# A two-layer graph kernel: layer 1's root products move from the middle into the edge turns, with two row buffers and paired scatter-adds

## The chip, the cores and the metric

The kernel runs on one core of one Trainium2 chip. Its metric is the device time of that core in microseconds (us), the median over runs. Time before: 5291.99 us, the median of 3 runs (5284.34 to 5294.64).

## What is computed

The reference chains two layers over a graph of 6250 nodes with 256 features and 200000 edges, sorted by destination. Cut to what matters:

```python
x = x + L0_gnn(layernorm(x))       # segment_sum(x[src] * weight, dst) @ W
x = x + L0_ffn(layernorm(x))       # two experts chosen for all rows, layer norm
# L1_gnn, on hn = layernorm(x), with seg = dst * 8 + edge_type:
sums = segment_sum(hn[src], seg);  cnt = segment_sum(ones, seg)
mean = sums / maximum(cnt, 1)
out  = einsum('nri,rio->no', mean, W) + hn @ W_root + bias
x = x + relu(out)
x = x + L1_ffn(layernorm(x))       # per row the two best of 8 experts, weighted
```

The term that moves is `hn @ W_root`.

## The kernel before

Nodes lie in 50 tiles of 128 rows (`NT`, padded to 6400 rows), two tiles to a batch, so 25 batches (`NB`). Edges lie in 392 groups of 512 (`NG`), eight groups to a turn (`RINGS`), so 49 turns. Everything is fp32. Each engine has its own program; they meet at named semaphores. The program has five stretches.

1. **Layer 0's edges** (to about 2100 us). GpSimd (POOL) gathers rows of `table0` by an indirect DMA, 128 rows each, four to a group (`pool_gather`, L295). TensorE (PE) multiplies each group by a one-hot matrix (`pe_turn`, L461), and VectorE (DVE) adds the product into `acc`. Between the turns run the "inverse turns" (`inverse_turn_dve`, `inverse_turn_pe`), which find for each edge one over the count of its destination and type. Each needs a row of 4096 destinations broadcast to all partitions, loaded by SyncE (SP) at L482. The four inverse turns of 49 that can't be made here are left for later.
2. **The middle** (about 2126 to 2930 us), a loop over the batches. `experts_part`, `first_products` (L1100) and `second_products` (L1111) are the feed-forward layer. `make_x2` on DVE gives the new rows `X` and their normed form `hn`. PE transposes `hn` (L1050), ScalarE (ACT) copies it to `hnT`, and `table_products` multiplies it by the matrices of the eight edge types, `Wrel`, in products 512 columns wide (L1127). ACT copies each to `Y` and SP stores it into `table1`. After the four products of a tile, two more matmuls (L1133) multiply `hnT` by the root matrix, the last 256 columns of `Wrel`. DVE adds the bias to them and starts `acc` (`start_sums`, L1635).
3. **The rest of the inverse turns** (about 2930 to 3005 us), `inverse_rest`. SP loads the row of the next turn into `dst_rest`, which is one buffer laid over `S1`, the one-hot matrices of layer 1. It waits for `rows_free`, which DVE raises at the end of each turn. Meanwhile ACT issues the loads of all 16 expert matrices, 512 KB each (L931, L932), and POOL the first turn of gathers of layer 1.
4. **Layer 1's edges** (about 3005 to 4946 us), again `pool_gather`, `pe_turn` and `dve_turn`. The ring holds eight groups: POOL gathers the group that is eight ahead as soon as PE has used its buffer. After three lead turns, `all_turns` puts the second feed-forward layer between the groups: `turns_of_pass` lists for each engine what it does at which group of six turns, which serve three batches a, c and b. A batch's `chain` begins with `norm` on DVE. That waits for the stored rows `x2in`, which SP loads back (L847), applies relu, adds, and takes statistics. Then come `make_q`, PE's transposes of `q` and the gates. The buffer `q` is the same as `hn` and `x2in`. Of each pass, batches a and c go densely through all 8 experts (`hidden`, L1159, and `output`, L1170). Batch b is routed: its rows are only listed for their two experts.
5. **The tail and the routed pass** (about 4946 to 5280 us). The last two batches are finished, then 24 tiles of 256 listed rows pass through their experts. POOL gathers rows of `q_dram` (L719) six tiles ahead (`LEAD`) and adds the results into `out` by indirect scatter-adds of 128 rows (L725), two to a tile. Each scatter-add waits until the one before it has landed (`added_out`). PE does transposes, first products (L1289) and second products (L1302).

## Time and profile before

| | us |
|---|---|
| median of 3 runs | 5291.99 |
| lowest, highest | 5284.34, 5294.64 |
| the profiled execution, its own time | 5281.7 |
| its span, first to last instruction | 5279.9 |

| engine | busy us | share of the span |
|---|---|---|
| PE (TensorE) | 3861.6 | 73% |
| POOL (GpSimd) | 3163.9 | 60% |
| DVE (VectorE) | 2425.7 | 46% |
| ACT (ScalarE) | 1506.3 | 29% |

The shares are averages over five stretches with different limits, so each stretch has to be read by itself. "Busy" leaves out waits and the instructions that only steer. The mean granted clock of TensorE is 0.860 of full speed.

### The profile page before, as it was taken

To read this page: it belongs to the slowest core of one execution; us is meant where nothing else is said; L and a number is where in the kernel's file an instruction comes from. 1 tells how busy PE (TensorE), PEld (TensorE's weight loads), DVE (VectorE), ACT (ScalarE), POOL (GpSimd) and SP (SyncE) were. 2 spreads that over 40 slices of the span, in tenths; PEclk is the share of its full clock that TensorE was granted. 3 is DMA by queue.
4 is the path that set the end of the run, shared out by engine and by line. 5 is a ranking of instruction groups with operands and counts; after the bars stand their busy time and mean duration, and the time that the engine had idled before them with its cause. 6 is when DMAs were issued, how large, how long until landed. Compare 5 with 4: busy or idle time off the path is not lost.

```text
span 5279.9 us, 73268 instructions
## 1 busy us (share of the span) xinstructions
PE 3861.6 (73%) x16470; PEld 3019.0 (57%) x16471; DVE 2425.7 (46%) x8619; ACT 1506.3 (29%) x3776; POOL 3163.9 (60%) x3309
## 2 busy tenths in 40 slices
PE   2555565556555554899999478898898989888886
PEld 1434444444444433566666257777777777777675
DVE  6455555555555555222222445454455454454421
ACT  3433343434333433222222012122122122122221
POOL 5777777777777773000000377777777777777344
PEclk9777777777766776999999689999999999999898
DMA  6344444444444443111111534434434344343233
GB/s 201 113 129 129 136 129 128 120 137 128 128 136 123 129 124 93 68 75 72 72 72 76 179 109 118 116 114 116 117 115 118 112 118 116 115 117 116 57 56 44
DMA packets 250544, 589.69 MB, mean 112 GB/s; under 512 B 60345, under 2 KB 113091, under 8 KB 243750
## 3 DMA queue, kind: packets, MB, share of 16 engines
q0 software_dynamic: 159744, 423.83, 28.5%
q1 hardware_dynamic: 70376, 139.85, 7.2%
q10 hardware_dynamic: 20000, 21.50, 1.2%
q8 instruction: 126, 2.06, 0.2%
q14 instruction: 298, 2.44, 0.2%
HBM read 499.61 MB, written 85.34 MB: 111 GB/s over the span
## 4 chain that ended last, share of the span: by engine, by line
PE 35%; POOL 22%; issue 18%; DVE 9%; DMA 7%; DVEq 6%; ACT 3%; ACTq 0%; POOLq 0%; SPq 0%
POOL G L295 22%; PE bank L461 10%; PE bank L1127 7%; PE bank L1170 4%; DMA out_dram<-G,S 3%; PE bank L1111 3%; PE bank L1100 3%; PE bank L1159 3%; DMA G<-table,idx_slot 2%; DVE acc L364 1%; ACT G L315 1%; PE bank L1050 1%; DVE S L332 1%; PE bank L1063 1%; DVE dst_hot L544 1%
## 5 line engine op out<-in xcount | busy, mean ns | idle before, releaser
L295 POOL DMA_INDIRECT G<-table,idx_slot x3136 | 2992.1, 954 | 1054.0 <-issue 971.1
L461 PE MATMUL bank<-G,S 128*128 128x264 f32 (+1 forms) x6272 | 1740.6, 434 | 502.6 <-ACT G L315 232.2
L461 PEld LDWEIGHTS bank<-G,S 128*128 128x128 f32 x6272 | 1331.8, 216 | 820.7 <-ACT G L315 280.0
L315 ACT ACTIVATE G<-G,edge_val 128x256 f32<-128x256 f32 x1568 | 665.9, 496 | 0.5 <-issue 0.5
L364 DVE SCALAR_TENSOR_TENSOR acc<-bank,marks_t,acc 128x264 f32 (+1 forms) x784 | 382.0, 487 | 589.6 <-PE bank L461 338.6
L710 POOL TENSOR_TENSOR ln_rs<-ln_ve,minus_half 128x2 f32<-128x2 f32 x50 | 34.8, 696 | 822.5 <-DVE ln_ve L1614 822.5
L1170 PE MATMUL bank<-wx,qh 128*128 128x256 f32 x2048 | 483.9, 391 | 5.0 <-DVE acc L1749 4.2
L1159 PE MATMUL bank<-qT,wx 128*128 128x256 f32 x2048 | 471.1, 384 | 0.0
L560 PE MATMUL bank<-inv_win,dst_hot 128*128 128x24 bf16 x1568 | 110.5, 186 | 489.9 <-DVE dst_hot L544 482.2
L335 DVE TENSOR_SCALAR S<-iota,lane_t,val_t 128x128 f32<-128x128 f32 x1568 | 440.5, 359 | 11.3 <-issue 3.8
L1170 PEld LDWEIGHTS bank<-wx,qh 128*128 128x128 f32 x2048 | 400.0, 197 | 65.3 <-issue 8.1
L1159 PEld LDWEIGHTS bank<-qT,wx 128*128 128x128 f32 x2048 | 394.8, 193 | 56.2 <-issue 0.3
L941 ACT ACTIVATE qh<-bank,b1e 128x256 f32<-128x256 f32 x512 | 213.3, 471 | 660.1 <-PE bank L1159 660.0
L560 PEld LDWEIGHTS bank<-inv_win,dst_hot 128*128 128x128 bf16 x1568 | 72.2, 107 | 545.1 <-DVE dst_hot L544 545.1
L332 DVE TENSOR_SCALAR S<-iota,lane_t 128x128 f32<-128x128 f32 x1568 | 352.1, 304 | 0.0
L1127 PE MATMUL bank<-Wrel,hnT 128*128 128x512 f32 x800 | 351.6, 592 | 0.7 <-ACT hnT L913 0.7
L1749 DVE SCALAR_TENSOR_TENSOR acc<-bank,cwS,acc 128x256 f32 (+1 forms) x256 | 112.1, 480 | 457.1 <-PE bank L1170 449.4
L312 ACT CAST idx_slot<-idx 128x4 int32 x392 | 72.4, 194 | 777.9 <-DMA G<-table,idx_slot 693.6
L1127 PEld LDWEIGHTS bank<-Wrel,hnT 128*128 128x128 f32 x800 | 151.9, 190 | 170.9 <-issue 167.4
L919 ACT COPY Y<-bank 128x512 f32<-128x512 f32 x200 | 117.3, 587 | 425.1 <-PE bank L1127 425.1
L312 ACT CAST idx_slot<-src_n 128x4 int32 x392 | 73.6, 188 | 563.4 <-DMA G<-table,idx_slot 563.2
L1600 DVE TENSOR_TENSOR wide_S<-bank,wx 128x512 f32<-128x512 f32 x25 | 17.3, 692 | 393.8 <-PE bank L1111 393.8
(286 smaller groups left out, 3388.3 us busy)
## 6 DMA issues: line engine op xcount, KB each, us to landing
table<-Y SPq DMA_DIRECT2D x200, 256.0 KB, 2.0
G<-table,idx_slot POOLq DMA_INDIRECT x3136
wx<-dst_dram SPq DMA_DIRECT2D x45, 1024.0 KB
wx<-in_W ACTq DMA_DIRECT2D x16, 512.0 KB, 15.4
wx<-in_x SPq DMA_DIRECT2D x5, 1280.0 KB, 13.4
table<-acc SPq DMA_DIRECT2D x5, 1280.0 KB, 10.3
x_dram<-wx SPq DMA_DIRECT2D x25, 256.0 KB, 2.2
dst_hot<-x_dram SPq DMA_DIRECT2D x25, 256.0 KB, 2.9
```

What stands on the lines that cost most here:

```text
L295: pool.indirect_dma_start(G[:, k, j, 0:D], None, table[:, :], bass.IndirectOffsetOnAxis(ap=idx_slot[:, k, j:j + 1], axis=0),).then_inc(gat ...
L315: last = nc.scalar.activation(G0[:, k, j, 0:D], G0[:, k, j, 0:D], ACT.Copy, scale=edge_val[:, bass.ds(g * 4 + j, 1)])
L332: hot = nc.vector.tensor_scalar(S[:, slot[0], j, :], iota[:, :], lane[:, c + j:c + j + 1], None, ALU.is_equal)
L335: hot = nc.vector.tensor_scalar(S[:, slot[0], j, :], iota[:, :], lane[:, c + j:c + j + 1], val[:, c + j:c + j + 1], ALU.is_equal, ALU.mult)
L364: v.scalar_tensor_tensor(out=acc_rows(lo), in0=ps[:, 0:width], scalar=marks_t[:, k, 0:1], in1=acc_rows(lo), op0=ALU.mult, op1=ALU.add).the ...
L461: mm = pe.matmul(bank[k % BANKS][:, 0:width], S[:, k % HOTS, j, :], G[:, k, j, 0:width], start=(j == 0), stop=(j == 3))
L560: mm = pe.matmul(ps[:, c * 3 * R:(c + 1) * 3 * R], dst_hot[:, slot, c * P:(c + 1) * P], rhs, start=True, stop=True)
L941: gelu = nc.scalar.activation(qh[:, e % 2, f, :], bank[4 + u][:, v * TOK:(v + 1) * TOK], ACT.Gelu, bias=b1e[:, e, f:f + 1])
L1100: mm = pe.matmul(bank[1 + u % 2][:, v * TOK:(v + 1) * TOK], Wsel1[:, n, k, f * P:(f + 1) * P], h0T[:, k, :], start=(k == 0), stop=(k == KD ...
L1127: mm = pe.matmul(bank[4 + r % 2][:, :], hnT[:, k, t * P:(t + 1) * P], Wrel[:, k, r * 2 * D:(r + 1) * 2 * D], start=(k == 0), stop=(k == KD ...
L1159: mm = pe.matmul(bank[4 + u][:, v * TOK:(v + 1) * TOK], W1e[:, e, k, f * P:(f + 1) * P], qT[:, side, k, :], start=(k == 0), stop=(k == KD ...
L1170: mm = pe.matmul(bank[6][:, t * D:(t + 1) * D], qh[:, e % 2, f, t * P:(t + 1) * P], W2e[:, e, f, :], start=(f == 0), stop=(f == KF - 1))
```

## The change

There are three parts.

**The root products.** The middle no longer multiplies by the root matrix. SP stores each batch's `hnT` in a DRAM tensor `hnT_dram` instead, and DVE starts `acc` with the bias alone. In layer 1, SP loads `hnT` back into the `q` buffer once `q` has been stored. PE multiplies it by `Wroot` into bank 7 (`root`) at a group chosen in `turns_of_pass`, and only then does SP load the rows `x2in` into the same buffer. `norm` first adds bank 7 to `acc`. The two halves of `Wroot` are loaded when the lead turns are done.

**Two row buffers.** `dst_rest` has two halves, S1 and the space of `qh`. SP loads the first row while the middle still runs (once `f2_ps` shows that the last second products are done), and later rows as soon as the other half is free. DVE's wait for the table's stores goes behind the inverse turns.

**Paired scatter-adds.** The two scatter-adds of a tile are issued one behind the other, and POOL waits once per tile. Empty places of the second go to rows of their own, so `out` and `q_dram` have 128 more rows.

```diff
         def table_part(b):
+                act.wait_ge(s["hnT_out"], b * 16 + 16)
                 act.wait_ge(s["hnT_ps"], b + 1)
...
             def store_table(b):
+                sp.wait_ge(s["hnT_sb"], b + 1)
+                sp.dma_start(hnT_dram...[:, bass.ds(b, 1), :]..., hnT[:, :, :]...).then_inc(s["hnT_out"], 16)
...
-                    pe.wait_ge(s["root_sb"], b * 2 + (t + 1))
-                    for k in range(KD):
-                        mm = pe.matmul(bank[6 + t][:, 0:D], hnT[:, k, t * P:(t + 1) * P], Wrel[:, k, R * D:],
-                                       start=(k == 0), stop=(k == KD - 1))
-                    mm.then_inc(s["root_ps"], 1)
...
             def start_sums(b):
-                for t in range(2):
-                    dve.wait_ge(s["root_ps"], b * 2 + (t + 1))
-                    v.tensor_tensor(acc[...], bank[6 + t][:, 0:D], bias_b[:, :], ALU.add).then_inc(s["root_sb"], 1)
+                v.tensor_copy(acc[:, bass.ds(b * 2, 2), 0:D], per_tile(bias_b)).then_inc(s["biased"], 1)
...
+            def root_products(b, ps):
+                pe.wait_ge(s["hnT_back"], b * 16 + 16)
+                for t in range(2):
+                    for k in range(KD):
+                        mm = pe.matmul(ps[:, t * D:(t + 1) * D], hnT_in[:, k, t * P:(t + 1) * P], Wroot[k][:, :],
+                                       start=(k == 0), stop=(k == KD - 1))
+                mm.then_inc(s["root_ps"], 1)
+            def root(b):
+                pe.wait_ge(s["root_free"], b + 1)
+                root_products(b, bank[7])
+            def first_root():
+                pe.wait_ge(s["experts_in"], 16 * 2 * NE)
+                pe.wait_ge(s["Wroot_in"], 16 * KD)
+                root(0)
...
-                        {0: y(0, 1), 2: h(0, 3), 3: y(0, 2), 5: h(0, 4), 6: y(0, 3)},
+                        {0: y(0, 1), 2: h(0, 3), 3: y(0, 2), 4: [lambda: root(c)], 5: h(0, 4), 6: y(0, 3)},
...
+            pe.wait_ge(seg[1]["added"], NG + BANKS)
+            root_products(NB - 1, bank[0])
             hidden(ND - 1, 1, 5)
...
-            def norm(b):
+            def norm(b, ps):
+                dve.wait_ge(s["root_ps"], b + 1)
+                v.tensor_tensor(acc[:, batch, 0:D], acc[:, batch, 0:D], ps[...], ALU.add)
                 dve.drain()
                 dve.wait_ge(s["x2_in"], b * 16 + 16)
...
+            def load_hnT(b, again=False):
+                if again:
+                    sp.wait_ge(s["q_out"], b * 16)
+                sp.dma_start(hnT_in..., hnT_dram...).then_inc(s["hnT_back"], 16)
+            def load_x2(b):
+                sp.wait_ge(s["root_ps"], b + 1)
                 sp.dma_start(x2in[:, :, :], ...).then_inc(s["x2_in"], 16)
...
+            first = sp.snap(inverse_reg[sp.engine], min_val=0, max_val=TURNS)
+            with sp.If(first < TURNS):
+                sp.wait_ge(s["f2_ps"], NB)
+                load_rows(sp, ..., dst_rest[:, 0:TE])
             store_table(NB - 1)
             for r in range(4):
                 sp.wait_ge(y_out[r], 16 * (NT + 1))
+            with sp.If(first + 1 < TURNS):
+                with sp.Fori(first + 1, TURNS) as j:
+                    rows = rest_rows(sp, j)
+                    sp.wait_ge(s["rows_in"], j * 16).then_inc(s["sp_passed"], 1)
+                    sp.wait_ge(s["rows_free"], j)
+                    load_rows(sp, j, rows)
...
+        def rest_rows(eng, j, at=0, size=TE):
+            half = rest_half[eng.engine]
+            eng.reg_sub(half, j, inverse_reg[eng.engine])
+            eng.reg_mod(half, half, 2)
+            return dst_rest[:, bass.ds(eng.snap(half, min_val=0, max_val=1) * TE + at, size)]
```

In the middle's loop on PE, this is the end of `table_products` for the second tile of a batch, before the change:

```order
L1127 MATMUL bank<-Wrel,hnT 128x512 [waits y_sb]
L1127 MATMUL bank<-Wrel,hnT 128x512
L1131 REGISTER_ALU
L1133 MATMUL bank<-Wrel,hnT 128x256 [waits root_sb]
L1133 MATMUL bank<-Wrel,hnT 128x256
L1140 REGISTER_ALU
```

And the same place now (L1180 is the line of L1127 before, L1187 the loop's end):

```order
L1180 MATMUL bank<-Wrel,hnT 128x512 [waits y_sb]
L1180 MATMUL bank<-Wrel,hnT 128x512
L1187 REGISTER_ALU
L1187 COMPARE_AND_BRANCH
L1103 MATMUL bank<-ident,dst_hot 128x128 [waits hn_ready]
```

The two root matmuls and their wait are gone from each tile. In layer 1, PE's second turn of a pass had an expert's output (L1170) and the next group (L461) around group 4; now the root products of batch c (L1258) stand between them (L1217 and L465 are the lines of L1170 and L461 before):

```order
L1217 MATMUL bank<-wx,rest_at 128x256 x7
L461 REGISTER_ALU [waits gathered1_3]
L465 MATMUL bank<-G,rest_at 128x256 [waits added1,S1]
L465 MATMUL bank<-G,rest_at 128x256 x3
L1264 ISA
L1255 ISA [waits root_free]
L1258 MATMUL bank<-Wroot,dst_hot 128x256 [waits hnT_back]
L1258 MATMUL bank<-dst_n,dst_hot 128x256
L1258 MATMUL bank<-Wroot,dst_hot 128x256
L1258 MATMUL bank<-dst_n,dst_hot 128x256
L461 REGISTER_ALU [waits gathered1_4]
```

Four matmuls and two waits came in; the groups kept their order. In the routed loop on POOL, two tiles before the change (L725 is a scatter-add, L719 a gather for a later tile):

```order
L725 DMA out_dram<-G,S 6400x256 [waits yo_ready,added_out]
L719 DMA G<-q_dram,S 128x256 [waits tile_idx_in]
L725 DMA out_dram<-G,S 6400x256 [waits added_out]
L719 DMA G<-q_dram,S 128x256
L725 DMA out_dram<-G,S 6400x256 [waits yo_ready,added_out]
L719 DMA G<-q_dram,S 128x256 [waits tile_idx_in]
```

And now (L739 and L733):

```order
L739 DMA out_dram<-G,rest_at 6528x256 [waits yo_ready,added_out]
L739 DMA out_dram<-G,rest_at 6528x256
L733 DMA G<-q_dram,rest_at 128x256 [waits tile_idx_in]
L733 DMA G<-q_dram,rest_at 128x256
L739 DMA out_dram<-G,rest_at 6528x256 [waits yo_ready,added_out]
L739 DMA out_dram<-G,rest_at 6528x256
```

The second scatter-add of a tile lost its wait and moved ahead of the tile's first gather.

## Rows read from the trace of the kernel before

**Rows 1.** the page, busy tenths of PE and POOL in 40 slices of 132 us

```profile
PE   2555565556555554899999478898898989888886
...
POOL 5777777777777773000000377777777777777344
```

**Rows 2.** timeline of PE, one batch of the middle: start, us, what, count, idle before and releaser

```profile
2181.20 7.17 PE L1100 MATMUL bank<-h0T,wx 128*128 128x256 f32 x32 [0.68 <-ACT h0T L900]
...
2203.18 1.03 PE L1133 MATMUL bank<-Wrel,hnT 128*128 128x256 f32 x4
2204.05 7.03 PE L1127 MATMUL bank<-Wrel,hnT 128*128 128x512 f32 x16
2210.91 1.03 PE L1133 MATMUL bank<-Wrel,hnT 128*128 128x256 f32 x4
...
2213.05 7.17 PE L1100 MATMUL bank<-h0T,wx 128*128 128x256 f32 x32 [0.68 <-ACT h0T L900]
```

**Rows 3.** timeline, end of the middle to the first edge products

```profile
2928.45 1.03 PE L1133 MATMUL bank<-Wrel,hnT 128*128 128x256 f32 x4
2930.03 0.44 ACTq L931 DMA_DIRECT2D wx<-in_W  x1
2935.26 55.34 SPq L482 DMA_DIRECT2D S<-dst_dram  x4
2949.41 0.23 DVE L536 TENSOR_SCALAR inv_win<-inv,marks_t 128x24 bf16 x1 [17.00 <-DMA S<-dst_dram]
2967.76 0.26 DVE L536 TENSOR_SCALAR inv_win<-inv,marks_t 128x24 bf16 x1 [8.10 <-DMA S<-dst_dram]
2981.31 0.23 DVE L536 TENSOR_SCALAR inv_win<-inv,marks_t 128x24 bf16 x1 [3.91 <-DMA S<-dst_dram]
2981.72 0.24 DVE L541 SCALAR_TENSOR_TENSOR inv_win<-inv,marks_t,inv_win 128x24 bf16<-128x24 bf16 x1 [0.17 <-issue]
3005.52 20.23 PE L461 MATMUL bank<-G,S 128*128 128x256 f32 x80 [3.62 <-DVE S L335]
```

**Rows 4.** timeline of POOL, its gathers for layer 1

```profile
3010.21 0.94 POOL L295 DMA_INDIRECT G<-table,idx_slot  x1 [37.69 <-PE bank L461]
...
4938.77 0.95 POOL L295 DMA_INDIRECT G<-table,idx_slot  x1 [0.30 <-issue]
```

**Rows 5.** waits of PE, 3100 to 4930 us: total us, times, longest

```profile
PE bank L1050 <- DVEq L1729: 77.4, 23, 9.8
PE bank L461 <- DMA G<-table,idx_slot: 72.9, 38, 5.7
```

**Rows 6.** timeline of the routed pass, PE and POOL

```profile
5053.87 3.62 PE L1302 MATMUL bank<-wx,qh 128*128 x16
...
5170.75 3.62 PE L1302 MATMUL bank<-wx,qh 128*128 x16
...
5240.31 3.71 PE L1302 MATMUL bank<-wx,qh 128*128 x16 [0.82 <-DVE G L1925]
5051.18 1.62 POOL L725 DMA_INDIRECT out_dram<-G,S  x1 [9.70 <-DVEq L1910]
...
5055.94 1.59 POOL L725 DMA_INDIRECT out_dram<-G,S  x1 [1.84 <-DMA out_dram<-G,S]
...
5271.38 1.55 POOL L725 DMA_INDIRECT out_dram<-G,S  x1 [2.96 <-DMA out_dram<-G,S]
```

**Rows 7.** groups of PE by line, 2132 to 2930 us: count, busy, mean ns, idle

```profile
L1133 PE MATMUL bank<-Wrel,hnT 128*128 128x256 f32 x200 | 51.3, 379 | 0.0
```

**Rows 8.** DMA issues: count, KB, median us to landing

```profile
dst_hot<-x_dram SPq DMA_DIRECT2D x25, 256.0 KB, 2.9
```

**Rows 9.** groups of DVE by line, 3100 to 4930 us

```profile
L1740 DVE TENSOR_TENSOR acc<-acc,bank 128x512 f32 (+1 forms) x23 | 15.7, 682 | 21.0 <-PE bank L1184 21.0
```

**Rows 10.** timeline around the end of the last turn, PE and DVE

```profile
4944.29 1.96 PE L461 MATMUL bank<-G,S 128*128 128x256 f32 x8 [0.29 <-DMA G<-table,idx_slot]
4974.97 0.69 DVE L1711 SCALAR_TENSOR_TENSOR acc<-acc,dst_hot 128x512 f32<-128x512 f32 x1
```

More of the change, by code:

```diff
@@ L189, in gnn_ffn_two_layers @@
         with ExitStack() as middle:
-            Wrel = sb("Wrel", [P, KD, (R + 1) * D], F32, middle)
+            Wrel = sb("Wrel", [P, KD, R * D], F32, middle)
             Wsel2 = sb("Wsel2", [P, 2, KF, D], F32, middle)
@@ L733, in tiles @@
                     pool.wait_ge(s["yo_ready"], m * JU + (u + 3)).then_inc(s["pool_passed"], 1)
+                    if not (first and u == 0):
+                        pool.wait_ge(s["added_out"], m * (32 * JU) + 32 * u).then_inc(s["pool_passed"], 1)
                     for t in range(2):
-                        if not (first and u == 0 and t == 0):
-                            pool.wait_ge(s["added_out"], m * (32 * JU) + (32 * u + 16 * t)).then_inc(s["pool_passed"], 1)
                         add_rows(u, t)
-                        if not last or u + LEAD < JU:
-                            if t == 0:
-                                pool.wait_ge(s["tile_idx_in"], m * JU + (u + LEAD + 1)).then_inc(s["pool_passed"], 1)
+                    if not last or u + LEAD < JU:
+                        pool.wait_ge(s["tile_idx_in"], m * JU + (u + LEAD + 1)).then_inc(s["pool_passed"], 1)
+                        for t in range(2):
                             gather_rows(u + LEAD, t)
@@ L1005, in _ @@
             store_q(NB - 1)
+            store_spill_q()
             hidden(ND - 1, 6)
@@ L1204, in fill_lists @@
                           start=(c == 0), stop=(c == 3)).then_inc(s["lists_ps"], 1)
+            def root_products(b, ps):
+                pe.wait_ge(s["hnT_back"], b * 16 + 16)
+                for t in range(2):
+                    for k in range(KD):
+                        mm = pe.matmul(ps[:, t * D:(t + 1) * D], hnT_in[:, k, t * P:(t + 1) * P], Wroot[k][:, :],
[8 more added lines that the diff above has]
+                root(0)
             def transpose_q(b, ps):
@@ L1324, in _ @@
             dve.drain().then_inc(s["y_sb"], 2)
-            dve.drain().then_inc(s["root_sb"], 2)
             dve.drain().then_inc(s["u1_sb"], 2)
@@ L1704, in make_gates @@
                 v.tensor_tensor(cwS[:, side, :, :], gs[:, 5, :, :], gs[:, 0, :, :], ALU.mult).then_inc(s["cw_ready"], 1)
-            def norm(b):
+            def norm(b, ps):
                 batch = bass.ds(b * 2, 2)
+                dve.drain()
+                dve.wait_ge(s["root_ps"], b + 1)
+                v.tensor_tensor(acc[:, batch, 0:D], acc[:, batch, 0:D], ps[:, :].rearrange("p (t d) -> p t d", t=2), ALU.add)
                 dve.drain()
@@ L1842, in _ @@
             v.memset(lists[:, :, :], 0.0)
+            dve.drain().then_inc(s["root_free"], 1)
             all_turns(dve, lambda t, units: dve_turn(dve, 1, t, units), lambda t: dve_turn(dve, 1, t, wide=True),
-                      turns_of_pass)
-            norm(NB - 2)
+                      turns_of_pass, lambda: dve.drain().then_inc(s["lead_done"], 1))
+            norm(NB - 2, bank[7])
             make_q(NB - 2)
@@ L1853, in _ @@
             add_expert(ND - 1, NB - 3, 1, 3)
-            norm(NB - 1)
+            norm(NB - 1, bank[0])
             make_q(NB - 1)
@@ L1900, in _ @@
             grow_lists(NS - 1, bank[3])
-            v.tensor_scalar(empty[:, :], lists[:, 0, :], 0.0, spill[:, :], ALU.is_equal, ALU.mult)
+            for t in range(2):
+                v.tensor_scalar(empty.rearrange("p (c t) -> p c t", t=2)[:, :, t],
+                                lists[:, 0, :].rearrange("p (c t) -> p c t", t=2)[:, :, t],
+                                0.0, spill[:, t:t + 1], ALU.is_equal, ALU.mult)
             dve.drain()
```

101 lines of the change are left out of this document (61 added, 40 removed).

## The prediction

> **What bounds the kernel now.** Start with the page's slices, since the 73% of PE is a mean over unlike stretches. Slices 1 to 16 are layer 0, with POOL at 7 and PE at 5: untouched by the change. From slice 17 to 22 PE stands at 9 and POOL at 0, then both fall; from slice 24 on POOL stands at 7 and PE at 8 to 9; the last slices drop again [rows 1]. So four places have to be read one by one.
>
> The middle, by the timeline of PE: the same product starts at 2181.20 and at 2213.05, a period of 31.85 us per batch, and the only idle times in it are 0.68 and 0.49 us [rows 2]. PE is the bound there.
>
> Between the middle and layer 1, by the timeline of all engines: PE's last product begins at 2928.45 and ends 1.03 us later, at 2929.48; its first edge product begins at 3005.52. In these 76.0 us DVE makes four inverse turns, and before each it waits for the row from DRAM, 17.00, 8.10, 3.91 and (a row like the third) about 4 us [rows 3].
>
> Layer 1, by POOL: it resumes at 3010.21, after PE has freed the first buffer, and its last gather starts at 4938.77. Those are 1536 gathers (48 turns of 32) in 1928.6 us, or 1.256 us each, against 0.95 + 0.30 us for one alone: POOL never really stops [rows 4]. PE waits 72.9 us for gathers from 3100 to 4930, and 77.4 us for q [rows 5]. So POOL is the bound, with PE close behind it.
>
> The routed pass, by PE and POOL: second products start 8.35 us apart, (5170.75 - 5053.87)/14. On POOL, 47 steps lie between the first scatter-add (5051.18) and the last (5271.38): 4.69 us each and 9.37 us for a tile's two, and what ends the idle time before one is the landing of the one before. POOL sets the end; PE had finished at 5244.02 [rows 6].
>
> **Part 1, root products out of the middle.** 200 matmuls of 256 columns leave it [rows 7], four at a time. Start to start such a four takes 2204.05 - 2203.18 = 0.87 us [rows 2]. Two fours in each of 25 batches: 25 x 1.74 = 43 us off the path. DVE's bias add becomes one copy. DVE isn't waited for: in this loop PE's idle times end on ACT copies and activations [rows 2]. SP gets one store per batch, issued before the eight table stores, at a time when PE is still in the second products. I cost it at nothing: the whole period is PE's, and a store landing late is only waited for one batch on. If ACT's new wait for that store did bind, each batch would pay some of a landing, 2.9 us for such a transfer by the nearest row [rows 8]. Term: -43.
>
> **Part 1, the same products in layer 1.** They cost PE 25 x 1.74 = 43 us again if the clock is full. `norm` gets an add of 128x512 from PSUM, 0.68 us by the nearest row [rows 9] and about 0.1 us of drain, and PE waits for q behind it: 0.8 x 23 = 18 us more of PE waiting. In the stretch measured 23 batches come by: 23 x (1.74 + 0.8) = 58 us, against 72.9 us in which PE starves for gathers [rows 5]. That is cover, but thin. POOL itself stops only if PE falls a whole ring behind, eight groups or 40 us. At the end of the layer PE's last group starts 4944.29 - 4939.72 = 4.6 us behind the last gather [rows 4, 10]. Once at the start PE is put back: the lead turns must be over before `Wroot` is loaded, then come the products, the load of x2 (2.9 us [rows 8]) and only then `norm`; I make that about 10 us. It fits the ring, so POOL doesn't see it, but PE has it to work off. Reload of `hnT` and x2 otherwise have 15 to 50 us each before they are needed. What I charge is PE's larger lag at the end of the layer: between 0 and 20 us. I take +4, near the lower end, because the starving exceeds the added work.
>
> **Part 2, two row buffers.** Count from PE's end in the middle. Turn 1 has its row early, loaded during the last batch, and DVE's first two one-hots are ready; it takes a turn. A turn costs 2981.31 - 2967.76 - 3.91 = 9.6 us with its overhead [rows 3]. Selecting the half adds three register instructions per group: between nothing and 0.17 us a group (the idle time that a branch leaves before L541 [rows 3]), so up to 1.4 us a turn, which I take. Turn 2's row can only be issued when the table's stores have landed, 3 us after PE's end, and then it runs against the expert loads, which ACT begins right after its last copy (2930.03, 0.6 us after PE's end [rows 3]). Before, the row issued at 2935.26 was used at 2949.41, 14.15 us; I take the same, so turn 2 starts at 17.2. Three turns of 11.0 and 1.6 us to the first product give 51.8 against 76.0: -24. If the row takes no more than the third did, 4 us, all four turns run one behind the other: 4 x 9.6 + 1.6 = 40, or -36. If turn 3's row takes 14 us as well: about -18.
>
> The Trainium skill, in "DMA: Bandwidth & Descriptors", section "Issuing engines are not separate DMA queues", says that DMAs issued by different engines end up on the same 16 DMA engines and interleave. This speaks against the second buffer: an earlier issue doesn't take the row out of the experts' way. The trace agrees: 17.00 us of waiting while the 16 loads were fresh, 3.91 when they were done [rows 3]. By that rule this term is -24, without it -36.
>
> **Part 3, paired scatter-adds.** A pair costs POOL 1.59 + 0.30 for the first, and from the second's start the 4.6 us that one step takes now: 6.5 us a tile in place of 9.37, and two gathers fit inside. That is under PE's 8.35, so PE becomes the bound, without the stalls of its last tiles. PE's last second product then starts at 5053.87 + 21 x 8.35 + 4.43 = 5233.65 (4.43 is 5240.31 less the product before it), ends at 5237.4, and DVE needs 1.2 us. The pair of the tile before begins at about 5234.3, its second add at 5236.2; the last tile's follow at 5240.8 and 5242.7. Before, the last began at 5271.38: -28.7 us [rows 6]. Term: -29. If two adds in flight shared what one has, the pair would cost 9.2 and nothing would be won.
>
> **The tail before it.** `norm` of the last two batches is 0.8 us longer each, the last root product (1.74) stands ahead of L1159 at 4974.48, and x2 of the last batch is loaded only after it, where `norm` has it at 4974.97 now [rows 10]; one more store stands on ACT's queue (0.4 us). Some of this hides behind ACT. Between +1 and +9; I take +4.
>
> **Sum.** -43 + 4 - 24 - 29 + 4 = -88. The profiled execution took 5281.7 us, which gives 5193.7; the runs' median is 10.3 us above it, so 5292 - 88 = 5204.
>
> **The rivals.**
> - *PE becomes a bound of layer 1.* For it: 58 us of added work against 72.9 of starving, and starving that ends in one turn can't be saved for another. Against it: each turn has some. The lag at the end grows by 10 to 40 us: 5214 to 5244.
> - *Paired adds win nothing,* because the second transfer waits for the first. For it: every add reads and writes DRAM. Against it: the moved bytes are few, a step is mostly latency (issue 1.6, landing 3.8). 5204 + 29 = 5233.
> - *The root products aren't hidden at all*, so that part 1 does nothing: 5204 - 4 + 43 = 5243.
> - *Slower than before:* PE reaches each batch's root products late, so reload of hnT (2.9), product (1.7), x2 (2.9) and add (0.8) lie bare one behind the other, 8.3 us on every one of 25 batches: 208 us, less the 73 of starving that they replace, on top of the forecast: 5204 + 135 = 5339. It decides from (88 + 73)/25 = 6.4 us bare per batch. Against it: root products stand three or more groups, 15 us, ahead of the `norm` that reads them.
> - *The rows come at once*: 5192, inside the range.
>
> **How the numbers follow.** Forecast, the rows early or late, 0.62; PE a bound 0.19; adds win nothing 0.10; products not hidden 0.04; slower 0.03; nothing measurable 0.02. The forecast's own bounds are its terms': 5292 - 43 - 36 - 30 + 1 = 5184 and, with the lag at 20, rows at -18 and the tail at +9, 5231. The range takes in the adds' case and part of the bound's: 5181 to 5236. A measurement of this kernel tells about 0.2%, 10 us, from no change. Faster 0.95, same 0.02, slower 0.03.
>
> **What would show it.** In the changed trace: a period of 30.1 us in the middle; 50 to 54 us from PE's last table product to its first edge product, with one wait of 6 to 8 us for a row before the second turn; POOL's 1536 gathers still in about 1930 us, and PE's last group 5 to 12 us behind the last; routed second products 8.35 us apart to the end, with DVE no longer waiting for landed adds. The prediction is wrong if POOL waits for PE in layer 1, if tiles come more than 9 us apart, or if PE idles in the middle.

## The result, and the profile after

The changed kernel takes 5213.97 us (median of 4 runs, 5208.98 to 5215.55) against 5291.69 (4 runs, 5284.34 to 5294.64) of the kernel before: a ratio of 0.9854, 95% interval 0.9836 to 0.9871. That is 77.7 us less where 88 were forecast. The profiled executions lie differently to their medians: 5281.7 before, 10.0 under the median, and 5215.55 after, 1.6 above it. Between these two traces the gain is 66 us. So the terms are compared stretch by stretch, each from PE's or POOL's own instructions.

| stretch | before | after | forecast | measured |
|---|---|---|---|---|
| start to first product of the middle | 2128.3 | 2133.9 | 0 | +5.6 |
| the middle, to PE's last table product | 801.1 | 761.5 | -43 | -39.6 |
| to the first edge product of layer 1 | 76.0 | 55.7 | -24 | -20.3 |
| to PE's last group of layer 1 | 1938.8 | 1950.1 | +4 | +11.3 |
| to the first second product of the routed pass | 101.2 | 106.3 | +4 | +5.1 |
| to the start of the last scatter-add | 225.9 | 197.5 | -29 | -28.3 |

(The "last table product" of before is the root product behind it.) The +5.6 lies in code that is the same in both; in the thirteen profiles of this study this stretch lies anywhere between 2125.3 and 2133.9.

The page's slices of PE and POOL, which answer to [rows 1], look the same but for their ends:

```profile
PE   2555555555565555699999579898998989899888
...
POOL 5777777777777775000000477777777777777445
```

PE's timeline in the middle answers to [rows 2]: one batch now takes 2216.17 - 2186.00 = 30.17 us where it took 31.85; the 32 table products stand in one row, with nothing between them, and the longer of the two idle times is 0.73 where it was 0.68.

```profile
2186.00 7.17 PE L1153 MATMUL bank<-h0T,wx 128*128 128x256 f32 x32 [0.73 <-ACT h0T L944]
...
2201.11 13.90 PE L1180 MATMUL bank<-Wrel,hnT 128*128 128x512 f32 x32
...
2216.17 6.09 PE L1153 MATMUL bank<-h0T,wx 128*128 128x256 f32 x27 [0.73 <-ACT h0T L944]
```

The transition, which answers to [rows 3], in the timeline of all engines:

```profile
2891.72 3.70 PE L1180 MATMUL bank<-Wrel,hnT 128*128 128x512 f32 x8 [1.17 <-ACT Y L964]
2895.78 0.44 ACTq L976 DMA_DIRECT2D wx<-in_W  x1
2902.10 20.72 SPq L484 DMA_DIRECT2D rest_at<-dst_dram  x3
2911.65 0.23 DVE L549 TENSOR_SCALAR inv_win<-inv,marks_t 128x24 bf16 x1 [5.50 <-DMA rest_at<-dst_dram]
2925.00 0.26 DVE L549 TENSOR_SCALAR inv_win<-inv,marks_t 128x24 bf16 x1 [1.79 <-issue]
2938.64 0.23 DVE L549 TENSOR_SCALAR inv_win<-inv,marks_t 128x24 bf16 x1 [1.79 <-issue]
2951.12 6.25 PE L465 MATMUL bank<-G,rest_at 128*128 128x256 f32 x14 [3.79 <-DVE rest_at L339]
```

PE ends at 2895.42. The first three DVE rows are the beginnings of turns 2, 3 and 4, at 2911.65, 2925.00 and 2938.64. Only turn 2 still waits for its row; a turn takes 13.35 and 13.64 us.

Layer 1 by POOL, which answers to [rows 4]:

```profile
2955.80 0.95 POOL L299 DMA_INDIRECT G<-table,idx_slot  x1 [13.40 <-PE bank L465]
...
4895.86 0.95 POOL L299 DMA_INDIRECT G<-table,idx_slot  x1 [0.30 <-issue]
```

1536 gathers in 1940.1 us, 11.5 more than before, and no gap between two of them is longer than 0.33 us: the gathers themselves are longer. And the waits of PE, 3100 to 4880 us, which answer to [rows 5]:

```profile
PE bank L1103 <- DVEq L1798: 82.7, 22, 7.0
PE bank L465 <- issue: 29.9, 6, 5.8
...
PE bank L465 <- DMA G<-table,idx_slot: 2.7, 4, 1.8
```

The waits for gathers have gone from 72.9 to 2.7 us. In their place stand six stops of 4.5 to 5.8 us, 29.9 in all, for which the profile names no releaser; before, stops without a releaser came to 0.8 us. The routed pass, which answers to [rows 6], PE and then POOL:

```profile
5007.54 3.62 PE L1372 MATMUL bank<-wx,rest_at 128*128 x16
...
5191.20 7.07 PE L1372 MATMUL bank<-wx,rest_at 128*128 x32
```

```profile
5013.10 1.63 POOL L739 DMA_INDIRECT out_dram<-G,rest_at  x1 [11.70 <-DVE G L1998]
5015.03 1.56 POOL L739 DMA_INDIRECT out_dram<-G,rest_at  x1 [0.30 <-issue]
...
5205.07 1.55 POOL L739 DMA_INDIRECT out_dram<-G,rest_at  x1 [0.30 <-issue]
```

Second products stand 5191.20 - 5007.54 = 183.66 us apart over 22 tiles, 8.35 each, to the end; POOL now waits for DVE's scaling, which waits for PE. Only the last pair, at 5203.21, waits for the landing of the one before. The last row of PE holds the last two tiles; the products of the last one begin at 5194.65, and the last add 10.4 us later. Before it was 5271.38 - 5240.31 = 31.1 us [rows 6].

Three things are to be explained: turns of 13.4 us where 11.0 were taken, 11 us more in layer 1, and how much cover the root products had.

### The profile page after: what moved, and what is told of

Its sections match the earlier page's. It is cut to its first block, busy times and chain, and to the rows that moved or that the text cites. A ratio compares the mean times of both kernels' runs of the same rounds, so it can differ in the third digit from the quotient of the medians.

```text
span 5213.8 us, 73582 instructions
## 1 busy us (share of the span) xinstructions
PE 3863.9 (74%) x16470; PEld 3029.7 (58%) x16471; DVE 2437.2 (47%) x8620; ACT 1496.1 (29%) x3776; POOL 3180.8 (61%) x3309
## 4 chain that ended last, share of the span: by engine, by line
PE 50%; issue 14%; DVE 13%; POOL 10%; DVEq 8%; ACT 2%; DMA 2%; ACTq 0%; POOLq 0%; SPq 0%
PE bank L465 15%; POOL G L299 10%; PE bank L1217 8%; PE bank L1180 6%; PE bank L1206 5%; PE bank L1153 4%; PE bank L1164 3%; PE bank L1359 2%; DVE acc L368 2%; PE bank L1372 2%; DVE S L336 2%; PE bank L1103 1%; DVEq L475 1%; DVE dst_hot L557 1%; PE bank L1116 1%
## 5 line engine op out<-in xcount | busy, mean ns | idle before, releaser
L465 PE MATMUL bank<-G,S 128*128 128x264 f32 x3136 | 942.7, 466 | 382.7 <-ACT G L319 237.2
L465 PEld LDWEIGHTS bank<-G,S 128*128 128x128 f32 x3136 | 711.5, 232 | 581.2 <-ACT G L319 286.4
L465 PE MATMUL bank<-G,rest_at 128*128 128x256 f32 x3136 | 786.0, 398 | 70.2 <-issue 29.9
L465 PEld LDWEIGHTS bank<-G,rest_at 128*128 128x128 f32 x3136 | 619.2, 200 | 177.7 <-issue 68.3
L1217 PE MATMUL bank<-wx,rest_at 128*128 128x256 f32 x2048 | 499.8, 400 | 4.5 <-DVE acc L1818 4.5
L986 ACT ACTIVATE rest_at<-bank,b1e 128x256 f32<-128x256 f32 x512 | 213.3, 471 | 912.9 <-PE bank L1206 912.7
L1217 PEld LDWEIGHTS bank<-wx,rest_at 128*128 128x128 f32 x2048 | 412.3, 203 | 69.6 <-issue 7.2
L339 DVE TENSOR_SCALAR rest_at<-iota,lane_t,val_t 128x128 f32<-128x128 f32 x1568 | 441.6, 358 | 11.1 <-issue 3.3
L1180 PE MATMUL bank<-Wrel,hnT 128*128 128x512 f32 x800 | 347.8, 592 | 1.9 <-ACT Y L964 1.2
L1180 PEld LDWEIGHTS bank<-Wrel,hnT 128*128 128x128 f32 x800 | 151.8, 190 | 183.1 <-issue 178.9
## 6 DMA issues: line engine op xcount, KB each, us to landing
wx<-in_x SPq DMA_DIRECT2D x5, 1280.0 KB, 13.4
```

Of the source, the lines that this page charges most:

```text
L339: hot = nc.vector.tensor_scalar(S[:, slot[0], j, :], iota[:, :], lane[:, c + j:c + j + 1], val[:, c + j:c + j + 1], ALU.is_equal, ALU.mult)
L465: mm = pe.matmul(bank[k % BANKS][:, 0:width], S[:, k % HOTS, j, :], G[:, k, j, 0:width], start=(j == 0), stop=(j == 3))
L986: gelu = nc.scalar.activation(qh[:, e % 2, f, :], bank[4 + u][:, v * TOK:(v + 1) * TOK], ACT.Gelu, bias=b1e[:, e, f:f + 1])
L1180: mm = pe.matmul(bank[4 + r % 2][:, :], hnT[:, k, t * P:(t + 1) * P], Wrel[:, k, r * 2 * D:(r + 1) * 2 * D], start=(k == 0), stop=(k == KD ...
L1217: mm = pe.matmul(bank[6][:, t * D:(t + 1) * D], qh[:, e % 2, f, t * P:(t + 1) * P], W2e[:, e, f, :], start=(f == 0), stop=(f == KF - 1))
```

## The experiments

All ratios are to the kernel before, measured beside it on the same chip; they are uncertain by 0.0013 to 0.0018, some 7 to 9 us. The stretches of the table come from one profile each.

| kernel | us | ratio | middle | transition | layer 1 | gathers | PE's lag | tail | routed |
|---|---|---|---|---|---|---|---|---|---|
| before | 5291.7 | 1 | 801.1 | 76.0 | 1938.8 | 1928.6 | 5.5 | 101.2 | 225.9 |
| changed | 5214.0 | 0.9854 | 761.5 | 55.7 | 1950.1 | 1940.1 | 5.3 | 106.3 | 197.5 |
| changed, second profile | 5207.1 | 0.9855 | 760.2 | 55.7 | 1946.7 | 1935.4 | 7.0 | 107.0 | 197.5 |
| part 1 alone | 5253.9 | 0.9938 | 759.7 | 80.7 | 1943.8 | 1933.6 | 5.5 | 105.7 | 228.6 |
| part 2 alone | 5265.3 | 0.9962 | 802.0 | 56.8 | 1939.3 | 1929.0 | 5.6 | 102.8 | 224.3 |
| part 3 alone | 5258.6 | 0.9943 | 802.0 | 77.5 | 1938.6 | 1928.4 | 5.5 | 103.6 | 197.6 |
| half once | 5196.2 | 0.9832 | 759.7 | 52.0 | 1941.9 | 1930.7 | 6.6 | 105.3 | 197.4 |
| sum in PSUM | 5205.6 | 0.9855 | 759.6 | 55.8 | 1944.1 | 1926.2 | 13.3 | 106.1 | 197.6 |
| experts late | 5201.2 | 0.9840 | 760.0 | 52.3 | 1946.3 | 1933.5 | 8.1 | 107.0 | 197.3 |
| all three | 5187.9 | 0.9818 | 760.2 | 47.7 | 1936.7 | 1926.3 | 5.4 | 106.8 | 197.3 |
| all three, again | 5189.4 | 0.9816 | 760.0 | 47.6 | 1945.0 | 1925.1 | 15.0 | 106.4 | 197.5 |
| two, less the sum | 5195.4 | 0.9826 | 761.4 | 47.6 | 1942.2 | 1929.0 | 8.3 | 105.4 | 197.4 |
| root products twice | 5237.5 | 0.9911 | 760.7 | 55.4 | 1974.7 | 1943.6 | 26.8 | 107.4 | 197.6 |

"Gathers" runs from the start of the first of the 1536 to the start of the last, "lag" from there to the start of PE's last group.

**Part 1 alone.** The changed kernel with one row buffer, turns and adds as in the kernel before:

```diff
-            load_rows(sp, ..., dst_rest[:, 0:TE])   # during the last batch
...
+            inverse_rest(sp, lambda j: inverse_turn_sp(sp, j, dst_rest[:, 0:TE]))
```

> Part 1 by itself on the kernel before: root products out of the middle, one row buffer, scatter-adds one by one as before. Forecast by the prediction's terms: -43 in the middle, +4 for the lag at layer 1's end and +4 in the tail, so -35 us, about 5257. What the changed kernel's trace showed for the same parts: -40 in the middle, +11 in layer 1, because the 1536 gathers took 1940 us and not 1929, and +5 in the tail, so -24 us, about 5268. If the longer gathers come with part 1, this trace shows 1938 to 1942 us from the second turn's first gather to the last; if they come with the other parts or with chance, 1928 to 1932. The rival that the root products are not hidden gives no change at all.

It is 30 us faster (0.9938, 0.9924 to 0.9951). The middle gives 41.5; the transition costs 4.7, layer 1 5.0, the tail 4.5. The gathers took 1933.6 us: neither as before nor 1938 or more. The transition's loss was in neither account. Its timeline:

```profile
2880.52 5.48 SPq L836 DMA_DIRECT2D table<-Y  x4
2885.33 0.44 ACTq L963 DMA_DIRECT2D wx<-in_W  x1
...
2894.01 56.70 SPq L484 DMA_DIRECT2D rest_at<-dst_dram  x4
2909.48 0.23 DVE L549 TENSOR_SCALAR inv_win<-inv,marks_t 128x24 bf16 x1 [17.80 <-DMA rest_at<-dst_dram]
```

The first row is loaded 9.0 us behind PE's end (2884.97), before it was 5.8 [rows 3]. Before, ScalarE's last copy of a table row ended at 2929.30 and the expert loads began 0.7 us behind it; here they begin while that copy, started at 2885.06, is still running, so the last stores and the fresh loads go out together. That this is the reason is argued here, and tried below in the changed kernel.

**Part 2 alone.** The kernel before with two row buffers; the root matrix gets a tile of its own so that the addresses stay those of the changed kernel:

```diff
-            Wrel = sb("Wrel", [P, KD, (R + 1) * D], F32, middle)
+            Wrel = sb("Wrel", [P, KD, R * D], F32, middle)
...
+            Wroot = sb("Wroot", [P, KD, D], F32, middle)
```

> Part 2 by itself on the kernel before: two row buffers, the first row loaded during the last batch; the root products stay in the middle, in tiles of their own. Forecast of the prediction -24 us, from PE's last table product to its first edge product 52 in place of 76 us. The changed kernel's trace gives 55.7 us there, with turns of 13.4 to 13.6 us: so -20 us, about 5272. Here the first one-hots of the first turn come a little later, since the bias adds of the last batch stand ahead of them, so 56 to 59 us. Layer 1's gathers as before, 1928 to 1932 us. Rival: the second row's wait for the expert loads eats all of it, 70 us or more.

19 us faster (0.9962, 0.9948 to 0.9975), 56.8 us in the transition, gathers at 1929.0. Its timeline has the turns bare, with no wait for a row at all:

```profile
2931.95 25.45 SPq L482 DMA_DIRECT2D rest_at<-dst_dram  x3
...
2946.14 0.23 DVE L547 TENSOR_SCALAR inv_win<-inv,marks_t 128x24 bf16 x1 [1.54 <-issue]
2959.56 0.23 DVE L547 TENSOR_SCALAR inv_win<-inv,marks_t 128x24 bf16 x1 [1.80 <-issue]
```

A turn takes 13.42 us here too. The expert loads run beside it as in the changed kernel; with them out of the way (experts late, below) turns still take 13.5 and 13.7 us, so this length belongs to part 2's code. And 1.8 us of each are the turn's own loads of its tile ranges. In [rows 3] they lay inside the wait of 3.91 us for the row.

**Part 3 alone.** The kernel before with the pairs and the spill rows:

```diff
+                    if not (first and u == 0):
+                        pool.wait_ge(s["added_out"], m * (32 * JU) + 32 * u)
                     for t in range(2):
-                        if not (first and u == 0 and t == 0):
-                            pool.wait_ge(s["added_out"], m * (32 * JU) + (32 * u + 16 * t))
                         add_rows(u, t)
```

> Part 3 by itself on the kernel before: paired scatter-adds and a second block of spill rows. Forecast -29 us, about 5263: tiles 8.35 us apart to the end, a pair's two issues 1.9 us apart. Rival: the second add of a pair waits for the first one's landing, tiles 9.3 us apart, and nothing is won. Everything before the routed pass as in the kernel before.

26 us faster (0.9943, 0.9929 to 0.9956), the routed pass 197.6 us in place of 225.9. The rival that the second add waits for the first is out: in POOL's timeline the two are issued 1.94 us apart, a pair waits for DVE and not for a landing, and an add lands 3.8 us after its issue (the median of 48) in the changed kernel as in the kernel before.

```profile
5057.73 1.63 POOL L725 DMA_INDIRECT out_dram<-G,S  x1 [11.66 <-DVE G L1936]
5059.67 1.56 POOL L725 DMA_INDIRECT out_dram<-G,S  x1 [0.30 <-issue]
```

Between the medians the three parts alone give 30 + 19 + 26 = 75 us and the whole change 78 (by the ratios 83 and 77): they add up within what the runs tell apart.

**The half worked out once per turn,** in the changed kernel:

```diff
+        def turn_rows(eng, j):
+            half = rest_half[eng.engine]
+            eng.reg_sub(half, j, inverse_reg[eng.engine])
+            eng.reg_mod(half, half, 2)
+            eng.reg_mul(half, half, TE)
+            start = eng.snap(half, min_val=0, max_val=TE)
+            return lambda at, size: dst_rest[:, bass.ds(start + at, size)]
```

> The changed kernel, with the half of the row buffer worked out once per inverse turn and not once per group, so that a group has one register instruction for it in place of three. If these instructions are what made a turn 13.4 us long where the prediction took 11.0, each of the three turns after the first gets about 1.2 us shorter (8 groups x 0.15), 55.7 us between PE's last table product and its first edge product becomes 52, and the kernel gains 4 us, about 5210. Rival: the turn's length is set by the loads of its ranges and by the wait for PE alone; then the turns stay at 13.4 us.

0.9832 (0.9818 to 0.9845), 52.0 us in the transition. Turns 2, 3 and 4 in its timeline:

```profile
2904.42 0.46 DVE L557 TENSOR_SCALAR inv_win<-inv,marks_t 128x24 bf16 x1 [6.42 <-DMA rest_at<-dst_dram]
2916.65 0.23 DVE L557 TENSOR_SCALAR inv_win<-inv,marks_t 128x24 bf16 x1 [1.76 <-issue]
2929.06 0.23 DVE L557 TENSOR_SCALAR inv_win<-inv,marks_t 128x24 bf16 x1 [1.65 <-issue]
```

12.23 and 12.41 us, 1.1 and 1.2 less, as expected. The kernel gained some 12 us by ratio, with intervals that still touch. The transition explains 3.7 of it; the gathers were 5 to 9 us shorter here, and the rest is within the uncertainty.

**The changed kernel again.**

> The changed kernel once more, beside the three that follow, for its time on the same chip and for what varies between two executions. If the length of its 1536 gathers in layer 1 (1940.1 us in the first profile, against 1928.4 to 1930.7 in four of the other kernels) belongs to the kernel, it is 1938 to 1942 again and 13 or more gathers that start under the addition of x2 take 1.2 us or more; if it is chance of one execution, it falls anywhere between 1929 and 1940. Time 0.985 of the kernel before.

The gathers took 1935.4 us, not 1938 to 1942 again, and 8 gathers under the addition, not 13, took 1.2 us or more. In the three kernels whose norm has no root sum they took 1928.4 to 1929.0 us, in the six profiles of kernels with the products moved once and the sum in SBUF anything from 1929.0 to 1940.1. So the gathers are longer with the moved products in most executions, and by how much changes from one to the next. The lines of all 1536 (ns, minimum, median and maximum), kernel before, then this second profile:

```profile
L295 POOL DMA_INDIRECT G<-table,idx_slot x1536: 942/946/1230, 3010.2 to 4938.8; - x192
```

```profile
L299 POOL DMA_INDIRECT G<-table,idx_slot x1536: 942/946/1452, 2949.9 to 4885.3; - x192
```

The first profile of the changed kernel reads 945/949/1421 (below). Its 1536 gathers add up to 1473.1 us against 1461.9 before. Of these 11.2 us, 4.6 are 3 ns on every single gather, which the second profile hasn't; 2.9 lie under the addition of x2, and 3.5 under two other VectorE instructions, the one-hots (L339, 1.9) and L1796 (1.6).

**The sum left in PSUM.**

```diff
-                v.tensor_tensor(acc[:, batch, 0:D], acc[:, batch, 0:D], ps[...], ALU.add)
+                root_sum = ps[:, :].rearrange("p (t d) -> p t d", t=2)
+                v.tensor_tensor(root_sum, acc[:, batch, 0:D], root_sum, ALU.add)
...
-                v.scalar_tensor_tensor(out=acc[:, batch, 0:D], in0=acc[:, batch, 0:D], scalar=0.0, in1=x2in[:, :, :],
+                v.scalar_tensor_tensor(out=acc[:, batch, 0:D], in0=root_sum, scalar=0.0, in1=x2in[:, :, :],
```

> The changed kernel, with the sum of aggregate and root products left in PSUM: the addition of x2 then reads one operand from SBUF and one from PSUM, where it read two from SBUF. In the changed kernel 15 gathers that overlapped this instruction were 0.29 us longer each, 4.3 of the 15.6 us by which all gathers together were too long. If VectorE's two SBUF operands are what holds the gathers up, no gather under this instruction is longer than 1.1 us, and the 1536 gathers take 4 us less than in the changed kernel of the same call: about -4 us. Rival: they are held up by the reloads and stores of that time; then gathers under the instruction stay 0.29 us long. The instruction itself should stay at 0.69 us or get a little longer.

The mechanism is shown for the addition of x2. In the changed kernel's timeline the addition of x2 (L1780, both operands in SBUF) begins 0.12 us ahead of a gather, and the gather takes 1.40 us in place of 0.95:

```profile
3785.37 0.69 DVE L1780 SCALAR_TENSOR_TENSOR acc<-acc,dst_hot 128x512 f32 x1 [0.17 <-issue]
3785.49 1.40 POOL L299 DMA_INDIRECT G<-table,idx_slot  x1 [0.30 <-issue]
```

With one operand in PSUM (L1781, 0.69 us again) the gather beside it takes 0.95:

```profile
3116.91 0.69 DVE L1781 SCALAR_TENSOR_TENSOR acc<-bank,dst_hot 128x512 f32 x1 [0.17 <-issue]
3117.26 0.95 POOL L299 DMA_INDIRECT G<-table,idx_slot  x1 [0.30 <-issue]
```

Of the 23 additions in layer 1 the changed kernel has 15 that begin 0.09 to 0.42 us ahead of a gather, which then takes 1.10 to 1.42 us, the longer the later the addition began; gathers that began before the addition took 0.95. With the sum in PSUM 11 gathers begin 0.09 to 0.38 us behind the start of an addition, each takes 0.95, and no gather of the whole layer is longer than 1.08. The lines of all 1536, changed kernel, then sum in PSUM:

```profile
L299 POOL DMA_INDIRECT G<-table,idx_slot x1536: 945/949/1421, 2955.8 to 4895.9; - x192
```

```profile
L299 POOL DMA_INDIRECT G<-table,idx_slot x1536: 942/946/1081, 2946.8 to 4873.0; - x192
```

The gathers took 1926.2 us, 9 to 14 less than in the changed kernel, more than the 4 expected: against the second profile, 4.5 us went under the addition, 3.2 under the one-hots and 1.2 under L1796. Why the last two went is open. No gain in time shows (0.9855 for both, uncertain by 0.0015): PE's lag grew from 7.0 to 13.3 us, so in this profile PE and not POOL sets the end of the layer.

The Trainium skill, in "SBUF — State Buffer", section "Who interferes with whom", says that a VectorE instruction with two SBUF inputs contends with a GpSimd instruction that reads SBUF. It also says, of VectorE in its 2-port modes, that whoever issues first gets the shared pair of ports for the whole instruction and the other fully blocks. The trace agrees where the addition is first: only then does it lengthen a gather, and the one shown is 0.45 us longer while 0.57 of the addition remained. In the other order it shows no blocking: an addition that begins while a gather is running keeps its 0.69 us.

**Expert loads behind the rows.**

```diff
             act.wait_ge(s["biased"], NB)
+            act.wait_ge(s["rows_in"], 16 * TURNS)
             for e in range(NE):
```

> The changed kernel, with the 16 expert loads issued only when the last of the rows has landed. If the row's wait is contention with these loads, the table's last stores land about 2 us after their issue and not 5, the second row's load is issued 3 us behind PE's last table product and not 6.7, no turn waits for a row, and from PE's last table product to its first edge product it takes 50 to 52 us in place of 55.7: -4 us, about 5210. Rival 1: the row's wait has nothing to do with the expert loads, 55.7 stays. Rival 2: the loads, 20 us later, slow the first gathers of layer 1 or hold PE up before its first unit, and layer 1 gets longer by what the transition gains or more.

0.9840 (0.9826 to 0.9853), 52.3 us in the transition, and in its timeline no turn waits for a row:

```profile
2890.93 2.05 SPq L836 DMA_DIRECT2D table<-Y  x2
...
2895.81 20.06 SPq L484 DMA_DIRECT2D rest_at<-dst_dram  x3
...
2904.52 0.23 DVE L549 TENSOR_SCALAR inv_win<-inv,marks_t 128x24 bf16 x1 [1.79 <-issue]
```

The second row's load is issued 3.9 us behind PE's end (2891.94), in the changed kernel it was 6.7. Layer 1 stays at 1946.3: neither rival holds. So the expert loads cost the changed kernel's transition 3.4 us. That they also explain most of the 4.7 us that part 1 alone lost there is likely, but it wasn't tried in that kernel.

**All three edits, twice, and two of them without the sum in PSUM.**

> The changed kernel with the half worked out once per turn, the sum left in PSUM and the expert loads behind the rows. If the three effects add up: 48 us from PE's last table product to its first edge product, 1536 gathers in 1928 to 1931 us, and a time 8 us under the changed kernel of the same call plus what the gathers give, so 10 to 14 us faster, 0.982 to 0.983 of the kernel before. Rival: a shorter transition only makes PE wait for the first gathers, which the buffers' release by PE starts; then the transition's gain is lost in the first turns of layer 1.

> The changed kernel with the half worked out once per turn and the expert loads behind the rows, but with the sum of root products written to SBUF as in the changed kernel: the kernel of all three edits less the one on VectorE's operands. If shorter gathers are worth time, it is 3 to 8 us behind all_three_again of the same call, with gathers in 1930 to 1937 us. Rival: PE, not the gathers, sets the end of layer 1 by now, so the gathers' gain only makes PE's lag larger, and both take the same time within 2 us.

> The kernel of all three edits once more, on the same chip as the one without the sum in PSUM: 0.982 of the kernel before, 48 us from PE's last table product to its first edge product, 1536 gathers in 1926 to 1928 us.

0.9818 (0.9805 to 0.9831) and 0.9816 (0.9803 to 0.9829): 97 us under the kernel before, some 19 under the changed one (5187.9 to 5207.1 on one chip). The transition's gains add up, 8 us. The kernel without the sum in PSUM is at 0.9826 (0.9813 to 0.9840), 6 us behind on the same chip; the intervals overlap, so this edit's worth in time isn't settled. Its gathers took 1929.0 us, a little less than the 1930 to 1937 expected; the three profiles with the sum in PSUM have 1925.1 to 1926.3. The two profiles of all three edits differ where nothing was changed: PE's lag is 5.4 in one and 15.0 in the other. The windows of the stretch in which it begins to arise (PEclk is the third value from the end), first and second profile:

```profile
3424.00:3665.00 241.00, 219.53 (x980) 187.48 (x979) 121.47 (x419) 48.97 (x129) 182.45 (x193) 0.95 0.41 119
```

```profile
3423.00:3664.00 241.00, 219.44 (x955) 187.19 (x954) 119.15 (x410) 47.56 (x127) 182.30 (x193) 0.92 0.41 119
```

Equally busy, a granted clock of 0.92 and not 0.95, and 25 products fewer; in the next 241 us it is 0.94 and 0.96, and 24 fewer. PE doesn't make this good by the end of the layer. It has hardly any waits for gathers left that could give way, 0.2 us in the second profile.

**Root products twice.** Every root product of layer 1 is computed a second time into the same place; nothing else changes.

```diff
-                for t in range(2):
+                for t in (0, 1, 0, 1):
```

> The changed kernel with every root product of layer 1 computed twice: 25 x 1.74 = 43 us more on PE, nothing more on any other engine or queue. It measures what cover is left. Theory, cover thin: in the second profile of the changed kernel PE still waits 17 us for gathers (27 in the first), so layer 1 grows by 16 to 26 us and PE's last group starts 20 us or more behind the last gather, or gathers stop for PE: 5223 to 5235. Rival 1, cover ample: PE makes the 43 us good out of its waits for q, and the time stays within 5 us of the changed kernel. Rival 2, no cover at all: 43 us more, 5250. The clock may fall with a busier PE, which would add to it.

0.9911 (0.9898 to 0.9925), 30 us slower than the changed kernel by ratio, a little more than expected. Layer 1 is 25 to 28 us longer, so 15 to 18 of the 43 us don't show. The clock did not fall: granted from 3000 to 4880 us were 0.96, and 0.94 in the changed kernel. PE's last group starts 26.8 us behind the last gather. The waits of POOL, 3000 to 4880 us, show that it was stopped now and then (in the changed kernel this row reads 8.5, 28, 0.3):

```profile
POOL G L299 <- PE bank L465: 26.9, 67, 2.5
```

That the missing 15 to 18 us were cover isn't shown, because something else got shorter: PE's stops at the start of a new pass of six turns. In the kernel before, two of them read:

```profile
3340.45 3.75 PE L461 MATMUL bank<-G,S 128*128 128x256 f32 x8 [4.99 <-DMA G<-table,idx_slot]
3581.91 3.75 PE L461 MATMUL bank<-G,S 128*128 128x256 f32 x8 [5.27 <-DMA G<-table,idx_slot]
```

Five such stops, of 5.0 to 5.7 us, are 26.9 of the 72.9 us. Each ends 0.2 us after a gather has landed, so PE does starve in them. Part 3 alone, whose layer 1 is the same code, shows the same place where the gather landed sooner:

```profile
3585.47 1.97 PE L461 MATMUL bank<-G,S 128*128 128x256 f32 x8 [1.80 <-DVE acc L364]
```

In the changed kernel the gather has landed 3.5 us (here) to 12 us before PE goes on, and yet the stop is long, put down to nothing:

```profile
3290.39 3.78 PE L465 MATMUL bank<-G,rest_at 128*128 128x256 f32 x8 [4.54 <-issue]
```

All nine profiles with the products moved once have six such stops of 4.5 to 6.1 us. With the products computed twice they are short again, 1.9 to 2.5 us:

```profile
3285.95 1.97 PE L465 MATMUL bank<-G,rest_at 128*128 128x256 f32 x8 [1.93 <-issue]
```

The six come to 13.3 us here and to 29.9 in the changed kernel, 16.6 less. (In the kernel before they come to 29.8, with part 3 and part 2 alone to 20.4 and 17.7.) The eight products behind a long stop take 3.8 us and not 2.0: the granted clock behind the one at 3290.39 is 0.50, the lower of its two levels (1.2 GHz), where it was 1.00 ahead of the stop; behind the short one at 3285.95 it is 1.00. So the shorter stops alone can account for what of the 43 us doesn't show, and little or no cover may be left. What the code does in the long stops, and why doubling the products shortens them, no view shows.

## Why the prediction was right, and where it was wrong

*The middle, -43.* Measured -39.6, and -39.8 to -41.5 in the other profiles with root products moved. 25 batches gave 1.6 to 1.7 us each: the two fours of 0.87 us, less 0.05 of a longer wait for ScalarE.

*The root products in layer 1, +4.* Here the step failed. It said that POOL's gathers stay at about 1930 us and that 58 us of work hide behind 72.9 of starving. The gathers took 1940.1 and 1935.4 us. The addition of x2 stood just ahead of 15 gathers where before it was 7 (4.3 us of added length against 1.4); some of the rest lay under other VectorE instructions, and 4.6 us were spread over every gather of that one execution. With the one operand in PSUM the gathers took 1926.2. Why the new sum brings more collisions is open: it may be no more than the moment at which it makes the addition start.

The other half of the step, the cover, came out otherwise than it was reasoned. PE's waits for gathers did give way, from 72.9 to 2.7 us, but the 26.9 us of them at pass boundaries freed nothing: stops as long took their place, so that PE stood there for 29.8 us before and 29.9 now, with the half clock behind each long stop. The forecast had counted them as cover, which was thus 27 us smaller than it said. They need not be so long: in the kernels without the moved products the same six boundaries stop PE for 1.8 to 3.1 us wherever the gather lands within 3 us. What makes the new stops is open. PE's lag, 5.3 us, was inside the range named (5 to 12), in part by luck: the slower gathers left PE more time. With the gathers at 1925 to 1926 us the lag was 13.3 and 15.0 in two profiles of three (5.4 in the third). The rival that PE becomes a bound is thus nearer than 0.19 said: hardly any waiting for gathers is left, and doubling the products costs 30 us.

*The transition, -24.* Measured -20.3, 55.7 us where 50 to 54 were named. Turn 2 started 16.2 us behind PE's end, forecast 17.2, but by two errors that cancel: the row was issued after 6.7 us and not 3, and took at most 9.4 us and not 14.15. The mis-sized term is the turn: 13.4 us and not 11.0. The load of its ranges, 1.8 us, had been subtracted with the wait of 3.91 in [rows 3], and the register instructions cost 8 x 0.25 = 2.0 us where 1.4 was the bound: 9.6 + 1.8 + 2.0 = 13.4. Working the half out once per turn took 1.2 of that away.

The Trainium skill's rule in "DMA: Bandwidth & Descriptors", section "Issuing engines are not separate DMA queues", that loads issued by different engines interleave on the same DMA engines, had spoken against the second buffer. The kernel with the expert loads behind the rows agrees with it, at 3.4 us; the two buffers by themselves were worth 19. Without the contention the transition took 52.3 us, so -24 and not the -36 that the prediction gave for that case, since the turns were longer. And the 17.00 us that it read as the cost of fresh loads hold 2.9 us ahead of the row's own issue at 2935.26 [rows 3]; from its issue to its use that row took 14.15.

*Paired adds, -29.* Measured -28.3. Second products are 8.35 us apart, a pair's two adds 1.9, and the last add begins 10.4 us behind the start of the last tile's products, where the forecast had 5242.7 - 5233.65 = 9.1.

*The tail, +4.* Measured +5.1, and +4.1 to +6.2 in the other profiles with part 1; part 2 alone had +1.6 and part 3 alone +2.4, so one or two microseconds of it are scatter.

*The sum.* -66 between the two profiles, -77.7 between the medians. The 22 us between -88 and -66 are 5.6 in the stretch that is the same in both, 3.4 in the middle, 3.7 in the transition, 7.3 in layer 1 and 1.8 behind it. The prediction built on a profiled execution 10 us under its median. On three other chips the kernel before had medians of 5284.4, 5284.9 and 5286.8, so that profile was closer to the usual than the median shown.

## What to carry to other kernels

When a wait is counted as cover, look in the changed trace at what stands in its place: here 70 us of waits for gathers went, but at the pass boundaries 30 us of stops stood there instead, for which the profile names no releaser. When a wait for data is taken away, what the engine did inside that wait (loading its own ranges, 1.8 us here) becomes part of the path. And where GpSimd's gathers set the pace, an operand of VectorE's long instructions taken from PSUM shortens the gathers beside them; what that is worth in time the runs here don't settle.

## What the runs showed of the hardware

- A VectorE instruction of 128x512 with both operands in SBUF that begins 0.09 to 0.42 us ahead of an indirect gather makes that gather 1.10 to 1.42 us long in place of 0.95; one with an operand in PSUM doesn't (0.95); one that begins after the gather doesn't either, and isn't lengthened itself (0.69).
- Three register instructions ahead of each VectorE instruction with a row half cost 0.25 us a group, on an engine that waits for them bare; two of them taken away gave back 1.2 us in 8 groups.
- With 16 loads of 512 KB issued together with the last 256 KB stores of the table, the load that waits for these stores was issued 6.7 us behind PE's end; with the 16 loads out of the way, 3.9.
- Two scatter-adds to different rows in flight together cost no more than one: the adds of a pair are issued 1.9 us apart, each lands 3.8 us after its issue (median) as a single one did, and the pass went at PE's pace.
- Behind a stop of PE of 4.54 us the granted clock was 0.50 (1.2 GHz) and eight products took 3.78 us; behind one of 1.93 us it was 1.00 (2.4 GHz) and they took 1.97. Both stops are at the same place of the program, in two kernels.
